# One decoder layer on eight cores: self-attention scores as 32-row products, maxima subtracted on GpSimd, one exponential per half batch, and a new order of the early work

**Trace summary.** The page is one execution under the profiler, slowest core; times in us unless marked ns, Lnnn a source line. Parts: engine busy times, 40 slices in busy tenths (PEclk is TensorE's granted clock), DMA queues, the critical chain, the costliest instruction groups (busy, mean ns, idle before and its releaser), DMA issues.

```text
span 265.8 us, 6481 instructions; the slowest of 8 cores (260.2 to 265.8 us)
## 1 busy us (share of the span) xinstructions
PE 228.9 (86%) x2567; PEld 174.1 (65%) x2567; DVE 193.9 (73%) x349; ACT 140.6 (53%) x334; POOL 160.5 (60%) x146
## 2 busy tenths in 40 slices
PE   7497899999997998979797958898586798999994
PEld 3385347555684666655464636787576798999894
DVE  2748599493533586898989997899923895899843
ACT  2667898975731277575673846357403660465000
POOL 5099724604090068979898899557879604607593
PEclk9889799999999999999999996589999999999999
DMA  5999762305969970069409960000259046971001
GB/s 152 281 277 342 272 203 97 111 2 86 155 263 136 127 300 1 2 96 188 202 2 128 273 242 2 1 2 4 33 143 391 38 44 178 376 256 70 2 0 63
DMA packets 11753, 36.84 MB, mean 139 GB/s; under 512 B 5506, under 2 KB 6274, under 8 KB 8778
## 3 DMA queue, kind: packets, MB, share of 16 engines
q1 hardware_dynamic: 11724, 36.44, 51.3%
HBM read 30.96 MB, written 0.42 MB: 118 GB/s over the span
## 4 chain that ended last, share of the span: by engine, by line
PE 32%; DVE 25%; DMA 16%; issue 9%; ACT 7%; POOL 6%; SPq 3%; POOLq 1%; DVEq 0%; ACTq 0%
PE psum L1224 20%; DVE ew_lo L862 7%; DMA raw<-ctx 7%; POOL acc L612 5%; DMA raw<-expert_w 5%; DVE negm L1078 5%; PE psum L1423 3%; DVE P_hi L1153 3%; PE psum L1430 2%; DMA QS<-qx_hi 2%; PE psum L1270 2%; DMA gateB<-gate_scratch 2%; ACT P L829 2%; ACT ew_hi L645 1%; ACT probs L725 1%
## 5 line engine op out<-in xcount | busy, mean ns | idle before, releaser
L598 POOL TENSOR_TENSOR P_lo<-P,P_hi 128x400 f16<-128x400 f32 (+1 forms) x48 | 62.2, 1303 | 32.7 <-DVE P_hi L1153 32.7
L1224 PE MATMUL psum<-nT_hi,ew_hi 128*128 128x100 f16 (+1 forms) x368 | 68.0, 227 | 3.0 <-DVE tmp L975 1.7
L1224 PE MATMUL psum<-nT_lo,ew_hi 128*128 128x100 f16 (+1 forms) x368 | 68.1, 227 | 0.0
L1224 PE MATMUL psum<-nT_hi,ew_lo 128*128 128x100 f16 (+1 forms) x368 | 68.1, 227 | 0.0
L645 ACT ACTIVATE ew_hi<-raw 128x512 f16<-128x512 f32 x64 | 37.1, 621 | 17.6 <-DMA raw<-expert_w 13.7
L829 ACT ACTIVATE P<-psum 128x400 f32<-128x400 f32 (+1 forms) x48 | 24.1, 502 | 33.3 <-PE psum L1473 33.1
L612 POOL TENSOR_TENSOR acc<-acc,tmp 128x800 f32<-128x800 f32 (+1 forms) x15 | 25.0, 1664 | 26.5 <-DVE tmp L975 24.6
L862 DVE SCALAR_TENSOR_TENSOR ew_lo<-raw,ew_hi 128x512 f16<-128x512 f32 x53 | 39.6, 795 | 0.0
L1224 PEld LDWEIGHTS psum<-nT_hi,ew_hi 128*128 128x128 f16 x368 | 36.6, 99 | 3.6 <-DVE tmp L975 2.1
L1153 DVE CAST P_hi<-P 128x400 f16<-128x400 f32 (+1 forms) x48 | 32.8, 684 | 6.7 <-ACT P L829 6.7
L1224 PEld LDWEIGHTS psum<-nT_lo,ew_hi 128*128 128x128 f16 x368 | 36.6, 99 | 0.1
(11 more groups left out here) (160 smaller groups left out, 542.7 us busy)
## 6 DMA issues: line engine op xcount, KB each, us to landing
raw<-expert_w SPq DMA_DIRECT2D x16, 1024.0 KB, 13.4
raw<-xqkv_w SPq DMA_DIRECT2D x3, 1024.0 KB, 10.0
raw<-ctx SPq DMA_DIRECT2D x4, 722.0 KB, 8.8
KS<-k_hi SPq DMA_DIRECT2D x8, 361.0 KB, 6.9
raw<-qkv_w SPq DMA_DIRECT2D x2, 1024.0 KB, 12.7
KS<-k_lo SPq DMA_DIRECT2D x4, 361.0 KB, 9.9
raw<-qkv_w SPq DMA_DIRECT2D x2, 512.0 KB, 7.5
raw<-out_w SPq DMA_DIRECT2D x1, 1024.0 KB, 7.0
```

Of the source, the lines that this page charges most:

```text
L598: pool.tensor_tensor(P_lo[r][0:m, 0:HB * T], P32[r][0:m, :], P_hi[r][0:m, 0:HB * T], ALU.subtract).then_inc(p_los, 1)
L1224: mm = pe.matmul(dst, a, b, start=(n == 0), stop=(n == 3 * KD - 1), skip_group_check=parts > 1)
```

**Starting point.**

| what | value |
| --- | --- |
| time, median of 3 runs | 267.38 us (267.25 to 270.99) |
| time of the profiled execution | 267.62 us |
| its span on the slowest core | 265.8 us (cores: 260.2 to 265.8) |
| TensorE (PE) busy | 228.9 us, 86% |
| VectorE (DVE) busy | 193.9 us, 73% |
| GpSimd (POOL) busy | 160.5 us, 60% |
| ScalarE (ACT) busy | 140.6 us, 53% |
| chain that ended last | PE 32%, DVE 25%, DMA 16%, issue 9%, ACT 7%, POOL 6% |

**Computes.**

```python
def _L0_attn_ref(x, qkv_w, qkv_b, out_w, out_b, decay_alpha):
    SCALE = float(np.sqrt(HEAD_DIM))
    ...
    qkv = x @ qkv_w.T + qkv_b
    qkv = qkv.reshape(B, T, 3, NHEAD, HEAD_DIM).transpose(2, 0, 3, 1, 4)
    q, k, v = (qkv[0], qkv[1], qkv[2])
    logits = jnp.einsum('bhqd,bhkd->bhqk', q, k) / SCALE
    pos = jnp.arange(T, dtype=jnp.float32)
    dist = jnp.abs(pos[None, :] - pos[:, None])
    alpha = jax.nn.softplus(decay_alpha)
    logits = logits - alpha[:, None, None] * dist[None]
    attn = jax.nn.softmax(logits, axis=-1)
    out = jnp.einsum('bhqk,bhkd->bhqd', attn, v)
    out = out.transpose(0, 2, 1, 3).reshape(B, T, D)
    return out @ out_w.T + out_b
...
x = x + _L0_attn_ref(_layernorm(x), ...)
x = x + _L0_xattn_ref(_layernorm(x), ctx_1024, ...)
x = x + _L0_ffn_ref(_layernorm(x), ...)
```

**Modification.** Keys and queries are stored plainly (qT, kT), and a head's score is a product over its own 32 rows: for each of the four blocks of 128 features there are four products of 32 rows by 100 columns, in four row groups, each into a bank of its own. Heads are stored by j (place in the block) first, so a half batch m now means two j of all four blocks. All of a batch is scored at once. VectorE copies the four key blocks, between chunks of the residuals of the value weights; ScalarE copies queries only. GpSimd makes the distance bias in 4 operations in place of 16 and clears no block-diagonal operand. The negative maxima are added by GpSimd, one pass for each half batch, before one exponential of ScalarE over the half batch; the sums are a reduction on VectorE. The value bias is loaded by itself, and the other bias rows and the router's weights are asked for after the cross-attention's key and value weights. The values' products come after the first scores and use banks 2 and 3; some banks and the order on each engine are anew.

```diff
...
-        kbd = at("kbd", [P, KD, LB, HB, T], F32)
-        qT = at("qT", [P, KD, NTK], F32)
-        probs = ring("probs", LB, [T, KD, HB * T], F32)
-        pT = ring("pT", LB, [T, KD, HB * T], F32)
-        decay_bias = at("decay_bias", [T, KD, HB * T], F32)
+        qT, kT = at("qT", [P, KD, NTK], F32), at("kT", [P, KD, NTK], F32)
+        probs = ring("probs", LB, [T, HB, KD * T], F32)
+        pT = ring("pT", LB, [T, HB, KD * T], F32)
+        decay_bias = at("decay_bias", [T, HB, KD * T], F32)
...
-        def score_bank(m, f2):
-            return (4, 6, 2, 4)[m] + f2
-        def turn_bank(m, f2):
-            return (6, 2, 4, 6)[m] + f2
-        ATTEND_BANK, OUT_BANK, LN2_BANK, Q_BANKS, WARM_UP_BANK = 2, 4, 6, (2, 3, 4, 5), 7
+        VALUE_BANK, SCORE_BANK = 2, 4
+        def turn_bank(m, j2):
+            return (2, 4, 6, 4)[m] + j2
+        ATTEND_BANK, OUT_BANK, LN2_BANK, Q_BANKS, WARM_UP_BANK = 2, 6, 4, (2, 3, 4, 5), 7
...
-            sp.dma_start(rows[:], row_bias).then_inc(rows_ld, 16)
+            sp.dma_start(vb_row, row_bias[:, 0:D]).then_inc(vb_ld, 16)
+            for piece in range(3, PIECE["xqkv", 2] + 1):
+                load(piece)
+            sp.dma_start(rows[:, D:], row_bias[:, D:]).then_inc(rows_ld, 16)
             sp.dma_start(router_raw[:], router_w).then_inc(router_ld, 16)
-            for piece in range(3, PIECE["ctx1", 1] + 1):
+            for piece in range(PIECE["wo", 0], PIECE["ctx1", 1] + 1):
...
-            pool.memset(kbd[:], 0.0).then_inc(kbd_set, 1)
...
-            for h in range(H):
-                pool.tensor_scalar(decay_bias[:, h // HB, (h % HB) * T:(h % HB + 1) * T], neg_dist[:],
-                                   softplus[:, 0, h:h + 1], None, ALU.mult).then_inc(decay_set, 1)
+            rates = softplus[:, 0, :].rearrange("q (f j) -> q j f", j=HB)
+            for j in range(HB):
+                pool.tensor_tensor(decay_bias[:, j, :].rearrange("q (f k) -> q f k", f=KD),
+                                   neg_dist[:].unsqueeze(1).to_broadcast([T, KD, T]),
+                                   rates[:, j, :].unsqueeze(2).to_broadcast([T, KD, T]), ALU.mult).then_inc(decay_set, 1)
...
+            def with_heads(m, column, op):
+                b, heads = m // 2, slice(m % 2 * H // 2, (m % 2 + 1) * H // 2)
+                pr = probs[b][:].rearrange("q j (f k) -> q (j f) k", f=KD)[:, heads, :]
+                return pool.tensor_tensor(pr, pr, column[b][:, heads].unsqueeze(2).to_broadcast([T, H // 2, T]), op)
+            def subtract_max(m):
+                pool.wait_ge(s1_max, m + 1)
+                with_heads(m, sm_max, ALU.add).then_inc(s1_sub, 1)
             def scale_probs(m):
-                b, hf = m // 2, m % 2
                 pool.wait_ge(s1_rec, m + 1)
-                heads = slice(hf * H // 2, (hf + 1) * H // 2)
-                pr = probs[b][:].rearrange("q f (j k) -> q (f j) k", j=HB)[:, heads, :]
-                pool.tensor_tensor(pr, pr, sm_sum[b][:, heads].unsqueeze(2).to_broadcast([T, H // 2, T]),
-                                   ALU.mult).then_inc(s1_nrm, 1)
+                with_heads(m, sm_sum, ALU.mult).then_inc(s1_nrm, 1)
...
+            subtract_max(0)
+            subtract_max(1)
             scale_probs(0)
+            subtract_max(2)
             scale_probs(1)
+            subtract_max(3)
+            scale_probs(2)
             pool.wait_ge(rows_ld, 16)
             add_bias(ln1, 0, ob_row)
-            scale_probs(2)
+            scale_probs(3)
             add_bias(ln1, 1, ob_row)
-            scale_probs(3)
...
-                if i < KD:
-                    act.activation(qT[:, i, :], src, ACT.Identity, bias=qkb_col[:, i:i + 1],
-                                   scale=1.0 / WS).then_inc(qk_ev, 1)
-                    return
-                for j in range(HB // 2):
-                    r = slice(HD * j, HD * j + HD)
-                    last = act.activation(kbd[r, i - KD, :, j, :], src[r, :].rearrange("p (b t) -> p b t", b=LB),
-                                          ACT.Identity, bias=qkb_col[r, i:i + 1], scale=1.0 / WS)
-                last.then_inc(k_ev, 1)
+                act.activation(qT[:, i, :], src, ACT.Identity, bias=qkb_col[:, i:i + 1],
+                               scale=1.0 / WS).then_inc(qk_ev, 1)
             act.wait_ge(qkb_ld, 16)
             qk_out(0)
             split_piece("qkv", 2)
             qk_out(2)
             qk_out(3)
-            act.wait_ge(kbd_set, 1)
-            qk_out(4)
-            qk_out(5)
             split_piece("ctx0", 0)
-            qk_out(6)
-            qk_out(7)
             split_piece("ctx0", 1)
...
             def exponentials(m):
-                b, hf = m // 2, m % 2
-                act.wait_ge(s1_max, m + 1)
-                for h in range(hf * H // 2, (hf + 1) * H // 2):
-                    pr = probs[b][:, h // HB, (h % HB) * T:(h % HB + 1) * T]
-                    last = act.activation(pr, pr, ACT.Exp, bias=sm_max[b][:, h:h + 1], accum_out=sm_sum[b][:, h:h + 1])
-                last.then_inc(s1_exp, 1)
+                pr = probs[m // 2][:, m % 2 * HB // 2:(m % 2 + 1) * HB // 2, :]
+                act.wait_ge(s1_sub, m + 1)
+                act.activation(pr, pr, ACT.Exp).then_inc(s1_exp, 1)
...
             exponentials(0)
+            split_piece("xqkv", 2)
             exponentials(1)
-            split_piece("xqkv", 2)
             evacuate("F1")
             turned_probs(0)
             exponentials(2)
...
-            split_piece("qkv", 2)
...
             def keys_out(i):
                 dve.wait_ge(qk_mm, i + 1)
-                for j in range(HB // 2, HB):
-                    r = slice(HD * j, HD * j + HD)
-                    last = dve.tensor_scalar(kbd[r, i - KD, :, j, :],
-                                             psum[r, 4 + i % 4, 0:NTK].rearrange("p (b t) -> p b t", b=LB), 1.0 / WS,
-                                             qkb_col[r, i:i + 1], ALU.mult, ALU.add)
-                last.then_inc(k_ev2, 1)
+                dve.tensor_scalar(kT[:, i - KD, :], psum[:, 4 + i % 4, 0:NTK], 1.0 / WS, qkb_col[:, i:i + 1], ALU.mult,
+                                  ALU.add).then_inc(k_ev, 1)
+            for kd in range(KD):
+                split(chunks_of(PIECE["qkv", 2])[kd])
+                if kd % 2 == 1:
+                    keys_out(KD + kd - 1)
+                    keys_out(KD + kd)
...
             def logits(m):
                 b, hf = m // 2, m % 2
-                dve.wait_ge(s1_mm, m + 1)
-                f, bk = slice(2 * hf, 2 * hf + 2), score_bank(m, 0)
-                dve.scalar_tensor_tensor(out=probs[b][:, f, :], in0=psum[0:T, bk:bk + 2, 0:HB * T], scalar=SCALE,
-                                         in1=decay_bias[:, f, :], op0=ALU.mult, op1=ALU.add).then_inc(s1_t, 1)
+                dve.wait_ge(s1_mm, b + 1)
+                j, bk = slice(2 * hf, 2 * hf + 2), SCORE_BANK + 2 * hf
+                dve.scalar_tensor_tensor(out=probs[b][:, j, :], in0=psum[0:T, bk:bk + 2, 0:KD * T], scalar=SCALE,
+                                         in1=decay_bias[:, j, :], op0=ALU.mult, op1=ALU.add).then_inc(s1_t, 1)
+            def largest(m):
+                b, hf = m // 2, m % 2
                 dve.wait_ge(s1_t, m + 1)
                 dve.tensor_reduce(sm_max[b][:, half(hf)], by_head(b)[:, half(hf), :], AX.X, ALU.max,
                                   negate=True).then_inc(s1_max, 1)
...
                 dve.wait_ge(s1_exp, m + 1)
+                dve.tensor_reduce(sm_sum[b][:, half(hf)], by_head(b)[:, half(hf), :], AX.X, ALU.add).then_inc(s1_sum, 1)
+                dve.wait_ge(s1_sum, m + 1)
                 dve.reciprocal(sm_sum[b][:, half(hf)], sm_sum[b][:, half(hf)]).then_inc(s1_rec, 1)
...
-            keys_out(4)
-            keys_out(5)
-            keys_out(6)
-            keys_out(7)
-            v_out(0)
-            dve.wait_ge(decay_set, H)
+            dve.wait_ge(decay_set, HB)
             logits(0)
             logits(1)
+            largest(0)
+            largest(1)
+            dve.wait_ge(vb_ld, 16)
+            v_out(0)
+            split_piece("xqkv", 1)
             v_out(1)
-            split_piece("xqkv", 1)
-            invert_sums(0)
             logits(2)
             logits(3)
+            invert_sums(0)
+            largest(2)
             invert_sums(1)
+            largest(3)
             evacuate("F1")
             split_piece("xqkv", 2)
+            evacuate("F2")
             invert_sums(2)
-            evacuate("F2")
+            evacuate("F3")
             invert_sums(3)
-            evacuate("F3")
             attended_lo(0)
...
-            def scores(m):
-                b, hf = m // 2, m % 2
-                for f2 in range(2):
-                    f = 2 * hf + f2
-                    mm = pe.matmul(bank(score_bank(m, f2), T, HB * T), qT[:, f, tokens(b)],
-                                   kbd[:, f, b, :, :].rearrange("p j t -> p (j t)"), start=True, stop=True)
```

(91 more changed lines are left out.)

**After the run.** Slower: a run takes 0.7% more time than it did.

The changed kernel takes 270.74 us (median of 20 runs), the kernel before 268.88 us in the same 20 rounds: ratio 1.007, 95% interval 1.004 to 1.0101. It is slower by about 1.9 us, where 4 us less were forecast.

A forecast was written before the change was run, and what follows sets the result against it. TensorE is full from 48 to 78 us, so reaching that stretch sooner was the gain; before it, ScalarE's key copies and VectorE bound the chain. -5 + 1 = -4 us, 267.4 - 4 = 263.4 us, range 260.5 to 266.8.

The forecast's parts named there:

- The scores at about 24 us, 3.8 us sooner: Early attention: with key copies moved from ScalarE to VectorE, score products start at about 24 us instead of 27.83.
- the first cross-attention product 5 us sooner: Start of cross-attention on TensorE: its first product begins near 33.3 us instead of 38.30, about 5 us earlier.
- VectorE's work up to this product would be otherwise the same: VectorE before the first cross-attention product: apart from the forecast changes, its work stays the same, so that product starts earlier.
- Something is given back: New softmax: four GpSimd passes of about 1.52 us and four VectorE sums of about 1 us; net loss 1 us.
- Carried to the end, since every later stage starts from it: From the early attention through TensorE's full stretch to the end: the net 4 us gain is kept.
- GpSimd's queue as the chain: Early-attention rival: GpSimd's in-order queue bounds, TensorE's clock drops; loses the 4 us and 2 more, about 269.5; no separate chance.

**Why the prediction was wrong.**

The forecast was 4 us less, 263.4 us (260.5 to 266.8); measured were 270.74 us, 1.9 us more than the kernel before (ratio 1.007). Its step for the early scores was right, and two later steps failed: what the new softmax gives back was sized too small, and the early gain was not carried to the end. The main cause of the slower time is that the change moved the blocks in which TensorE's instructions are loaded onto places where they hold up the tail: the unchanged rest of the kernel took 174.32 us instead of 171.63, and 171.71 with the blocks put back by padding.

- *The scores at about 24 us, 3.8 us sooner; the first cross-attention product 5 us sooner.* The scores came at 23.84 us in the mean of the cores instead of 27.64. The sixteen 32-row products of a batch took 1.00 us. The first cross-attention product came at 33.06 us, near the 33.3 that were forecast; but the 38.30 us from which the 5 were counted are the slowest core's, the mean before was 36.62, so it came 3.6 us sooner. That VectorE's work up to this product would be otherwise the same did not hold: with the old softmax put back it came at 31.35 us.
- *"Something is given back", 1 us.* This term was mis-sized: the new softmax gave back 3.1 us. With the old softmax put back into the changed kernel, the queries of the cross-attention were sent at 72.66 us instead of 75.75 (76.57 before). I had priced the new passes by their own length and looked for the bound in GpSimd's queue. But GpSimd waited 5.36 us for VectorE there, and VectorE was the full engine: it was busy for 9.97 and 9.90 of 10 us in the two stretches from 28 to 48 us. The passes cost it twice: its own sums (0.97 us each), and the slowing of its residuals while GpSimd worked (3.88 and 4.61 us for four, 2.48 us with GpSimd idle). The second price stood in the trace before: 2.49 us for four residuals with GpSimd idle, 4.06 us beside its passes. On core 1 the slowing fell on GpSimd instead: VectorE's residuals took 2.49 us there, one of GpSimd's passes 3.84 us in place of 1.52, and the queries were sent at 73.99 us, on the other seven cores at 75.54 to 77.25. How much of the 3.1 us is the sums and how much the slowing was not told apart. The Trainium skill, "SBUF — State Buffer", section "Who interferes with whom", says that a VectorE instruction with two SBUF inputs contends with a GpSimd instruction that reads SBUF; these residuals are such instructions, and the trace agrees.
- *"Carried to the end, since every later stage starts from it".* This failed, and it is what turned a gain into a loss. The unchanged work from the cross-attention's first exponential to the end took 174.32 us instead of 171.63. The smaller score products are 96 more instructions on TensorE, and its blocks of 16 KB come at nearly the same places of its stream on every core, so the change moved them over the whole rest of the kernel. One then met the write of the second batch's gates to DRAM, from where they are read back for all partitions; it landed after 3.08 us in the mean of eight cores instead of 1.35. Padding the changed kernel by 160 instructions, to 256 more than before, brought the landing back to 1.35 us and that stretch to 171.71 us; the padding cost 7.4 us at the start of that kernel, so its total could not show the gain. Adding 96 instructions to the kernel before, by a warm-up of more and smaller products and nothing of the change, made it 1.6% slower and that stretch 1.4 us longer. Over eight profiles of eight cores the write landed after 2.32 us or more on all 22 cores where a block came in its way, and after 1.38 us or less on the 42 others. The length of the stream alone does not decide which cores are hit: with the old softmax put back, and the stream as long as in the changed kernel, four of eight were.
- Where the 2.7 us lie: the landing's own 1.7 us are not lost one for one. On 8 of the 22 cores with a late landing the end came 52.6 us after the write was issued, as on the best with an early one; there the first half of the gates was back within 8.3 us of the issue. In the changed kernel 0.6 us of the 2.7 come before that write, most of it on one core whose granted clock was 0.50 (1.2 GHz) from 192 to 196 us. Behind the write, TensorE's waits for the products with the late gates (1.59 to 2.17 us on four cores) are 0.8 us more in the mean than before. Its waits for instructions (2.29, 2.96 and 1.44 us on three cores, where expert weights are loaded) are 0.7 more; padding by waits left none over 0.7 us. The remaining 0.6 us was not isolated; in the 50 us behind the write five cores had a stretch at a granted clock of 0.50, in the kernel before one. The profiled execution also overstates the loss of the mean core: over 16 executions the changed kernel's cores end 0.8 us later in the mean than before, and the slowest of them about 2 us later.
- With both taken away, the old softmax and the padded stream, the kernel took 264.65 us in one execution (268.07 before), its cores ending 3.4 us sooner in the mean: the 4 us that were forecast, nearly, though one execution gives no interval.
- *GpSimd's queue as the chain* was my strongest way to the other side, 269.5 us. That the time came near it is luck. The way did not come true: GpSimd was busy for 11.2 of the 20 us from 28 to 48 us on core 4, and waited 5.36 us for VectorE between its passes.

The Trainium skill, "Runtime: NRT & Kernel Launch", section "Instruction fetch mechanics", says that instructions come in 16 KiB blocks of 256 and that crossing a block is mostly hidden. The blocks are seen here (one packet of 16 KB, 0.99 us); that they are hidden does not hold in this kernel's tail, where one cost up to 2.8 us on a 6.2 KB write (4.13 instead of 1.34 us) and one late block cost TensorE up to 3.91 us. Why the landing comes 1.0 to 1.1 us after the end of the last, delayed packet, and not 0.35 us as otherwise, stays open.

**What to carry to other kernels.**

Before moving a pass to another engine, read from the trace what the neighbours' instructions take while that engine works and while it is idle, and add that difference to the price; then ask which engine is full in the stretch, not which queue is new. A change in the number of instructions on an engine moves its instruction blocks for the whole rest of the kernel: look for them under small latency-bound transfers and under large loads, and check an unexplained late loss by padding the stream. Before a late transfer is charged with a loss, look on each core whether an engine waited for it. Read stages as means over the cores, take the earlier figure as a mean too, and remember that the time is that of the slowest core.

**What was not expected of the hardware.**

- Sixteen f32 products of 32 rows by 100 columns in four row groups and banks took 1.00 us, and they cover one batch; four products of 128 rows by 400 columns for the same scores took 2.85 us at full granted clock (4.60 us where it was partly at a lower one) in the kernel before.
- Waits on a semaphore that was long set are not free on TensorE: with 192 of them among the products, the same 20 warm-up products of 400 columns took 10.72 us in the kernel before instead of 5.04 (core 4); with 240, 40 products of 200 columns took 13.77 us.
